# Token features' sines as float32r high and low parts, and four edits that go with it

## The chip, the cores and the metric

The kernel runs on one core of a Trainium2 chip. The metric is the device time of one execution in microseconds. Before the change three runs took 2463.66, 2465.01 and 2466.85 us (median 2465.01).

## What is computed

For 8 batches of 512 tokens, each token has 3 channels of 192 numbers. Every number is multiplied by 2 pi and by six frequencies; sines and cosines of that are the features, and one matrix turns the 6912 features of a token into a row of 192. 32 text rows are appended, then one attention block (12 heads of 64) and one soft mixture of experts follow, each behind a layer norm and added to its input.

```python
xb = 2.0 * jnp.pi * xyz[..., None] * freq_bands
feat = jnp.concatenate([jnp.sin(xb), jnp.cos(xb)], axis=-1).reshape(b, n, -1)
h = jnp.einsum('bnf,of->bno', feat, W)
h = jnp.concatenate([h, txt], axis=1)
h = h + attention(layernorm(h))
h = h + soft_moe(layernorm(h))
```

## The kernel before, in words

Three phases follow each other: tokens (`tok_phase`), attention (`attn_phase`) and experts (`ffn_phase`). All rows `h` stay in SBUF. The change lies in the token phase and at the opening of attention.

**Token phase.** The 576 numbers of a token are cut into four chunks of 128 partitions and one of 64; the last chunk holds its 64 rows twice, so that one half serves as sines and the other as cosines (`c` = 0 to 4 in the code). A *unit* is one chunk and two of the six frequencies, so 1024 columns (2 frequencies x 512 tokens); a batch has 15 units (`NU`). The engines pass units on through three slots (`SLOTS`):

- VectorE (DVE) multiplies x by the frequency and adds a large constant (line 246, two instructions of 512 columns), subtracts the constant again (line 249, 1024 columns) so that a whole number is left, multiplies once more and takes the whole number off (line 257, two of 512), and forms the absolute value (line 262; line 265 in the last chunk).
- ScalarE (ACT) takes the sine of the turn (line 295) and, from the absolute value, the cosine (line 298); in the last chunk one Sin does both (line 302). `copy_out` (line 311) moves the four sums of a batch from PSUM to `h`.
- TensorE (PE) adds up, for each of four tiles of 128 tokens, 54 fp32 products of 128x128 features by 128x192 weights (line 358). Each fp32 product appears in the trace as two passes.
- GpSimd (POOL) meanwhile splits the weights of the expert phase into float32r high and low parts, 1024 columns at a time: load, copy to float32r (line 204), subtract (line 206), and two stores to device memory. Each of the eight pieces waits for the stores of the one before. At the end of the phase POOL also forms the low parts of the q,k,v weights (lines 219 and 222), from one staging tile that SyncE (SP) loads twice.

Each engine's program is written out in order; semaphores (`Tally`, a count for each batch) tie them. A matmul in the float32r type is one pass; a float32r operand has fewer bits than fp32, so where fp32's precision is wanted the kernel adds products of high and low parts.

After unit 13 of the last batch PE transposes the normalised rows of batch 0 (`lead_rows`), which DVE, POOL and ACT prepare (`ln.whole`); unit 14 and the first q and k products follow.

**Opening of attention.** The order of each engine's steps is a list (`ATTN_ORDER`): S is a score product, V a value product, Q a q or k product, T a transpose of probabilities, P probabilities times values. In every batch S0.0 stands before V0 on PE, and the other Vs stand between scores. S0.0 needs q and k rearranged by DMAs (`stack`). The output weights `at_wo` are awaited by PE before the first listed step.

Of the kernel before, what the change touches and what calls it, by code (L numbers as in the profile page):

```python
# [33 lines left out]
CH = 5  # L34
# [12 lines left out]
FM = FH // P  # L47

# [34 lines left out]
class Lead:  # L83


    def __init__(self, nc, ctx, sem, h, rows):
# [3 lines left out]
        with ExitStack() as turns:  # L90
            def later(name, shape):
# [6 lines left out]
                     (("kept_phi0h", ES), ("kept_phi0l", ES), ("kept_phi1s", ES),  # L98
# [6 lines left out]
        self.w_in = [sem(f"at_w_in{i}") for i in range(2)]  # L105
        self.w_hi, self.w_lo = sem("at_w_hi"), sem("at_w_lo")
# [10 lines left out]
def tok_phase(nc, sem, h, lead, aps):  # L117
# [3 lines left out]
    NU = CH * 3  # L121
    SLOTS = 3

    made = [0]
    for u in range(NU):
        made.append(made[-1] + (2 if u // 3 < CH - 1 else 1))
    with ExitStack() as ctx:
        def sb(name, shape, dt=F32):
            return ctx.enter_context(nc.sbuf_tensor(name, shape, dt))
        w = sb("tok_w", [P, NKU, D])  # L130
        freq = sb("tok_freq", [P, BANDS])
        x = sb("tok_x", [P, CH, NX])
        shifted = sb("tok_shifted", [P, 2, NX])
        whole = sb("tok_whole", [P, 2, NX])
        turn = sb("tok_turn", [P, SLOTS, 2, NX])
        absturn = sb("tok_absturn", [P, SLOTS, 2, NX])
        feat = sb("tok_feat", [P, SLOTS, 2, 2, NX])
        sc = sb("tok_sc", [P, 3])
        stage = sb("at_stage", [P, W3])
# [12 lines left out]
        shifted_ok = Tally(sem("tok_shifted_ok"), 2 * NU)  # L152
        whole_ok = Tally(sem("tok_whole_ok"), NU)
        turn_ok = Tally(sem("tok_turn_ok"), 2 * NU)
        abs_ok = Tally(sem("tok_abs_ok"), NU)
        feat_ok = Tally(sem("tok_feat_ok"), made[-1])
# [3 lines left out]
        block = ctx.enter_context(nc.Block())  # L160

        @block.sync
        def _(sp):
# [4 lines left out]
            for c in range(CH):  # L168
                sp.dma_start(x[:, c, :], x_d[0, c]).then_inc(x_in[c].sem, 16)
                k0, k1 = 2 * BANDS * c, min(2 * BANDS * (c + 1), NKU)  # L170
                sp.dma_start(w[:, k0:k1, :].rearrange("p k n -> p (k n)"), w_d[:, k0 * D:k1 * D]).then_inc(w_in[c], 16)
            sp.dma_start(h[0:NT, NTILE - 1:NB * NTILE:NTILE, :],
                         txt_d.rearrange("b n d -> n b d")).then_inc(txt_in, 16)
            sp.dma_start(stage[:, :], w0_d).then_inc(lead.w_in[0], 16)
# [7 lines left out]
            sp.wait_ge(lead.w_lo, 1)  # L182
            sp.dma_start(stage[:, :], w1_d).then_inc(lead.w_in[1], 16)
# [3 lines left out]
        def _(pool):  # L187
            pool.memset(rows.ident[:, :], 0.0).then_inc(rows.ident_ok, 1)
# [7 lines left out]
            pieces = [(phi0_d, "phi0", 0), (phi1_d, "phi1", 0)]  # L196
            pieces += [(src, name, c) for src, name in ((w1a_d, "w0"), (w1b_d, "w1")) for c in range(0, NE * FH, ES)]
            for i, (src, name, c) in enumerate(pieces):
                cols = slice(c, c + ES)
                if i:  # L200
                    pool.wait_ge(lead.kept_ok, 32 * i)
                pool.dma_start(part[:, :], src[:, cols]).then_inc(part_in, 16)
                pool.wait_ge(part_in, 16 * (i + 1))
                pool.tensor_copy(part_h[:, :], part[:, :]).then_inc(part_done, 1)
                pool.wait_ge(part_done, 2 * i + 1)
                pool.tensor_tensor(part_l[:, :], part[:, :], part_h[:, :].bitcast(F32),
                                   ALU.subtract).then_inc(part_done, 1)
                pool.wait_ge(part_done, 2 * i + 2)
                if name.endswith("0"):
                    dsts = [(lead.kept["kept_%sh" % name][:, cols], part_h[:, :]),  # L210
                            (lead.kept["kept_%sl" % name][:, cols], part_l[:, :])]
                else:
                    both = lead.kept["kept_%ss" % name]
                    dsts = [(both[0:D1, cols], part_h[0:D1, :]), (both[D1:P, cols], part_l[D1:P, :])]
                for dst, piece in dsts:
                    pool.dma_start(dst, piece).then_inc(lead.kept_ok, 16)

            pool.wait_ge(lead.w_hi, 1)
            pool.tensor_tensor(lead.w0l[:, :], stage[:, :], lead.w0h[:, :].bitcast(F32),
                               ALU.subtract).then_inc(lead.w_lo, 1)  # L220
            pool.wait_ge(lead.w_hi, 2)
            pool.tensor_tensor(lead.w1l[:, :], stage[:, :], lead.w1h[:, :].bitcast(F32),
                               ALU.subtract).then_inc(lead.w_lo, 1)
# [3 lines left out]
        def _(dve):  # L227
            for s in (x_used, shifted_ok, whole_ok, turn_ok, abs_ok):
                s.start(dve)

            dve.memset(sc[0:D1, 0:1], TWO_PI)
            dve.memset(sc[D1:P, 0:1], -TWO_PI)
# [3 lines left out]
            dve.wait_ge(f_in, 16)  # L236
            with dve.Fori(0, NB) as b:
                for u in range(NU):
                    c, jp, s = u // 3, u % 3, u % SLOTS
                    if jp == 0:  # L240
                        x_in[c].wait(dve, b, 16)

                    turn_ok.wait(dve, b, 2 * u)
                    for jj in range(2):
                        j = 2 * jp + jj
                        dve.tensor_scalar(shifted[:, jj, :], x[:, c, :], freq[:, j:j + 1], MAGIC,
                                          ALU.mult, ALU.add).then_inc(shifted_ok.sem, 1)
# [1266 lines left out]
```

## Time and profile before

| | |
|---|---|
| profiled execution | 2465.73 us |
| its span, first to last instruction | 2463.8 us |
| PE busy | 2333.4 us, 95% |
| DVE busy | 1758.8 us, 71% |
| ACT busy | 1438.6 us, 58% |
| POOL busy | 296.2 us, 12% |
| token products (line 358) | 3456 passes, 570.5 us busy |
| first q,k product starts | 593.25 us |

Busy time is the time in which an engine has an instruction under way. Matmuls are pipelined, so the distance from one start to the next says more than a duration. Times of rows count from the start of the span.

### The profile page before, as it was taken

The page shows a single profiled execution, that of the slowest core. Times are in us where ns is not written, and L with a number is a line of the kernel's source. Part 1 is how long each engine was busy: PE and PEld are TensorE (multiplying, and loading weights), DVE is VectorE, ACT ScalarE, POOL GpSimd, SP SyncE. Part 2 cuts the span into 40 slices and gives each one's busy share as a digit, 9 for nine tenths or more (in the row PEclk, how much of TensorE's full clock was granted, in tenths as well). Part 3 has the DMA queues.
Part 4 walks back from the last instruction along what each step waited for, and adds up shares of the span by engine and source line. Part 5 has one row for each costly group of instructions (what it writes and reads, how often), then busy time and mean ns, then how long its engine had stood idle before and what let it go on. Part 6 is the DMA issues. An engine that isn't in the chain of part 4 may idle for free. (4 is left out here: it accounts for less than half of the span.)

```text
span 2463.8 us, 44044 instructions
## 1 busy us (share of the span) xinstructions
PE 2333.4 (95%) x15802; PEld 2191.1 (89%) x15802; DVE 1758.8 (71%) x3187; ACT 1438.6 (58%) x2958; POOL 296.2 (12%) x410
## 2 busy tenths in 40 slices
PE   8899999998999999999999999999899999999999
PEld 8899999997898989989898998988697798789788
DVE  9999888895787877787787778778636535644643
ACT  4344344452787777777777777777635435434542
POOL 3400000011011111111111111111201001000100
PEclk9899999998999999999999999999999999999999
DMA  6300000001322323222222322234100000000000
GB/s 220 111 21 17 21 17 17 21 24 43 71 53 66 71 48 71 51 67 57 64 68 48 70 57 61 57 71 137 72 6 2 7 7 0 7 7 0 7 7 7
DMA packets 70206, 112.56 MB, mean 46 GB/s; under 512 B 24896, under 2 KB 29632, under 8 KB 68672
## 3 DMA queue, kind: packets, MB, share of 16 engines
q1 hardware_dynamic: 67136, 100.40, 15.9%
q0 software_dynamic: 2944, 10.49, 1.4%
q8 instruction: 78, 1.28, 0.2%
q14 instruction: 48, 0.39, 0.1%
HBM read 32.78 MB, written 9.63 MB: 17 GB/s over the span
## 5 line engine op out<-in xcount | busy, mean ns | idle before, releaser
L358 PE MATMUL tok_acc<-tok_w,tok_feat 128*128 128x192 f32 x3456 | 570.5, 329 | 20.7 <-ACT tok_feat L295 10.0
L358 PEld LDWEIGHTS tok_acc<-tok_w,tok_feat 128*128 128x128 f32 x3456 | 568.1, 192 | 22.6 <-issue 10.2
L752 ACT ACTIVATE at_pt_h<-at_bank 128x512 fp32r<-128x512 f32 (+2 forms) x576 | 303.8, 542 | 105.2 <-PE at_bank L952 66.6
L829 DVE TENSOR_REDUCE at_negmax<-at_slot 128x1 f32<-128x544 f32 (+1 forms) x432 | 308.7, 717 | 67.1 <-PE at_slot L931 52.6
L836 DVE TENSOR_TENSOR at_pt_l<-at_bank,at_pt_h 128x512 fp32r<-128x512 f32 (+1 forms) x432 | 281.1, 655 | 79.1 <-ACT at_pt_h L752 75.4
L952 PE MATMUL at_bank<-ident,at_prob 128*128 128x128 f32 (+1 forms) x1920 | 289.1, 274 | 28.1 <-DVE at_pt_h L836 18.0
L745 ACT ACTIVATE at_prob<-at_slot,at_negmax 128x544 f32<-128x544 f32 x384 | 272.4, 710 | 44.7 <-DVE at_negmax L829 41.3
L709 POOL TENSOR_TENSOR h<-at_scaled,h 128x192 f32<-128x192 f32 (+1 forms) x288 | 162.8, 593 | 942.4 <-issue 942.4
L964 PE MATMUL at_o<-at_pt_h,at_v_s 128*128 128x272 f32 x960 | 264.5, 309 | 0.0
L952 PEld LDWEIGHTS at_bank<-ident,at_prob 128*128 128x128 f32 (+1 forms) x1920 | 210.4, 131 | 57.2 <-issue 47.7
L930 PE MATMUL at_slot<-at_k_s,at_q_s 128*128 128x272 f32 x768 | 228.0, 316 | 30.4 <-ACT at_prob L745 16.8
L295 ACT ACTIVATE tok_feat<-tok_turn 128x1024 f32<-128x1024 f32 x96 | 101.6, 1058 | 239.1 <-PE tok_acc L358 183.7
L931 PE MATMUL at_slot<-at_k_z,at_q_s 128*128 128x272 f32 x768 | 207.1, 288 | 0.0
L257 DVE SCALAR_TENSOR_TENSOR tok_turn<-tok_x,tok_freq,tok_whole 128x512 f32<-128x512 f32 x240 | 181.0, 795 | 36.4 <-ACT tok_feat L298 16.6
L967 PE MATMUL at_o<-at_pt_l,at_v_s 128*128 128x272 f32 x768 | 204.3, 288 | 0.0
L930 PEld LDWEIGHTS at_slot<-at_k_s,at_q_s 128*128 128x128 f32 x768 | 145.0, 189 | 41.8 <-ACT at_prob L745 25.1
L964 PEld LDWEIGHTS at_o<-at_pt_h,at_v_s 128*128 128x128 f32 x960 | 174.4, 188 | 4.0 <-DVE at_pt_h L836 1.3
L984 PE MATMUL at_slot<-at_wo,at_o_s 128*128 128x192 f32 x768 | 142.6, 329 | 6.4 <-ACT at_o_s L756 6.4
L931 PEld LDWEIGHTS at_slot<-at_k_z,at_q_s 128*128 128x128 f32 x768 | 145.4, 189 | 0.0
L967 PEld LDWEIGHTS at_o<-at_pt_l,at_v_s 128*128 128x128 f32 x768 | 145.1, 189 | 0.0
L1238 ACT ACTIVATE ff_hid<-ff_slot,ff_b 128x256 f32<-128x256 f32 x192 | 73.6, 482 | 110.0 <-PE ff_slot L1354 110.0
L984 PEld LDWEIGHTS at_slot<-at_wo,at_o_s 128*128 128x128 f32 x768 | 122.7, 190 | 10.5 <-issue 8.0
(193 smaller groups left out, 4574.7 us busy)
## 6 DMA issues: line engine op xcount, KB each, us to landing
at_k_s<-at_qk_h SPq DMA_DIRECT2D x192, 136.0 KB, 2.4
at_q_s<-at_qk_h SPq DMA_DIRECT2D x96, 136.0 KB, 2.4
at_q_s<-at_q_l SPq DMA_DIRECT2D x96, 136.0 KB, 2.4
at_k_z<-at_k_l SPq DMA_DIRECT2D x96, 136.0 KB, 2.4
tok_x<-in_x_dram SPq DMA_DIRECT2D x40, 256.0 KB, 2.6
tok_w<-in_w_tok_dram SPq DMA_DIRECT2D x4, 1152.0 KB, 10.4
out_dram<-h SPq DMA_DIRECT2D x8, 384.0 KB, 2.7
at_stage<-in_w_qkv_dram SPq DMA_DIRECT2D x2, 1152.0 KB, 13.9
```

The lines of the kernel that those rows point to most:

```text
L257: dve.scalar_tensor_tensor(turn[:, s, jj, :], x[:, c, :], freq[:, j:j + 1], whole[:, jj, :], ALU.mult, ALU.subtract).then_inc(turn_ok.sem, 1)
L358: last = pe.matmul(acc[t][:, 0:D], feat[:, s, kind, jj, t * P:(t + 1) * P], w[:, k, :], start=(k == 0), stop=(k == NKU - 1))
L745: act.activation(dst.rearrange("p (a n) -> p a n", a=2), slot_view(b, step, tq, HALF), ACT.Exp, bias=negmax[0:tq, n, i:i + 1], accum_out=r ...
L752: last = act.activation(dst, src, ACT.Copy)
L829: dve.tensor_reduce(negmax[0:tq, n, i:i + 1], slot_view(b, step, tq, HALF), AXXY, ALU.max, negate=True).then_inc(max_ok.sem, 1)
L836: last = dve.tensor_tensor(dst, src, high.bitcast(F32), ALU.subtract)
L930: pe.matmul(slot[0:tq, a, 0:HALF], q_s[:, par, e, q], k_s[:, par, e, k], start=True, stop=False)
L931: last = pe.matmul(slot[0:tq, a, 0:HALF], q_s[:, par, e, q], k_z[:, par, e, k], start=False, stop=True)
L952: last = pe.transpose(bank[0:kw, t * P:(t + 1) * P], prob[:, n % 2, t, (i - 1) * P:(i - 1) * P + kw], ident[:, :])
L964: last = pe.matmul(o_ps[:, a, 0:HALF], v_s[:, t, n, :], pt_h[:, t, q], start=(t == 0), stop=(t == NTILE - 1))
L967: last = pe.matmul(o_ps[:, a, 0:HALF], v_s[:, t, n, :], pt_l[:, t, q], start=False, stop=False)
L984: last = pe.matmul(dst, o_s[:, rows], wo[:, n, :], start=True, stop=True)
```

## The change

- **Weights.** The sine weights are split by POOL at the start of the program, one chunk at a time (`w_part`, 6 x 192 columns), into `[high | low]` pairs of 384 columns. They lie in the tiles that later hold the q,k,v weights (`lead.w0h` to `lead.w1l`), chunk `c` in the c-th of these. The cosine and mixed weights stay fp32 and are loaded as before.
- **Features.** ACT multiplies x by the frequency (`scale_x`, one unit ahead, two buffers). DVE adds the large constant, then forms the negative turn in one instruction, and the absolute value. ACT takes the sine twice, once into fp32 (`whole_sin`) and once into float32r (`sin_h`); DVE subtracts them into `sin_l`, one unit later.
- **Products.** In the first four chunks, `sin_h` by `[high | low]` (384 columns), the cosine in fp32 (192), `sin_l` by high (192 columns, float32r). The sums in PSUM have two halves of 192, which DVE adds into `h` (`add_halves`, in place of ACT's `copy_out`), after two units of the next batch.
- **Other splits.** The q,k,v weights are split like the expert weights and go through device memory: 14 pieces instead of 8, piece i after batch `i * 6 // 14` is added up. SP loads each of the four tiles back once PE is done with the sine weights in it, in the last batch.
- **Attention.** In batch 0 the five value steps come ahead of all others on all engines.

The diff, cut:

```diff
+KEPT = 14
+SIN = (CH - 1) * BANDS
...
+        w_hl = [t[:, :].rearrange("p (k n) -> p k n", n=2 * D) for t in (lead.w0h, lead.w0l, lead.w1h, lead.w1l)]
...
 # sync
-            sp.wait_ge(lead.w_lo, 1)
-            sp.dma_start(stage[:, :], w1_d).then_inc(lead.w_in[1], 16)
+            sp.wait_ge(lead.kept_ok, 32 * KEPT)
+            for c, (dst, name) in enumerate(((lead.w0h, "a0h"), (lead.w0l, "a0l"), (lead.w1h, "a1h"), (lead.w1l, "a1l"))):
+                feat_used.wait(sp, NB - 1, 3 * (c + 1))
+                sp.dma_start(dst[:, :].bitcast(F32), lead.kept["kept_" + name].bitcast(F32)).then_inc(lead.w_in, 16)
...
 # gpsimd
+            for c in range(CH - 1):
+                if c:
+                    pool.wait_ge(w_split, 2 * c)
+                pool.dma_start(w_part[:, :, :].rearrange("p k n -> p (k n)"),
+                               w_d[:, 2 * c * BANDS * D:(2 * c + 1) * BANDS * D]).then_inc(w_part_in, 16)
+                pool.wait_ge(w_part_in, 16 * (c + 1))
+                pool.tensor_copy(w_hl[c][:, :, 0:D], w_part[:, :, :]).then_inc(w_split, 1)
+                pool.wait_ge(w_split, 2 * c + 1)
+                pool.tensor_tensor(w_hl[c][:, :, D:2 * D], w_part[:, :, :], w_hl[c][:, :, 0:D].bitcast(F32),
+                                   ALU.subtract).then_inc(w_split, 1)
...
+            pieces = [(src, name, c, min(ES, W3 - c)) for src, name in ((w0_d, "a0"), (w1_d, "a1"))
+                      for c in range(0, W3, ES)]
...
+                acc_out.wait(pool, i * 6 // KEPT, 4)
...
 # vector
+                    xf_ok.wait(dve, b, 2 * u + 2)
+                    turn_ok.wait(dve, b, u)
+                    dve.tensor_scalar(shifted[:, :, :], xf[:, u % 2, :, :], MAGIC, None,
+                                      ALU.add).then_inc(shifted_ok.sem, 1)
+                    shifted_ok.wait(dve, b, u + 1)
...
+                    dve.scalar_tensor_tensor(turn[:, s, :, :], shifted[:, :, :], MAGIC, xf[:, u % 2, :, :],
+                                             ALU.subtract, ALU.subtract).then_inc(turn_ok.sem, 1)
...
+                    if 0 < u <= NS3:
+                        r = (u - 1) % SLOTS
+                        feat_used.wait(dve, b, u - 1 - SLOTS + 1)
+                        whole_ok.wait(dve, b, u)
+                        feat_ok.wait(dve, b, made[u - 1] + 1)
+                        dve.tensor_tensor(sin_l[:, r, :, :], whole_sin[:, (u - 1) % 2, :, :],
+                                          sin_h[:, r, :, :].bitcast(F32), ALU.subtract).then_inc(low_ok.sem, 1)
+            def add_halves(b):
+                for t in range(4):
+                    if t < 3:
+                        acc_ok.wait(dve, b, t + 1)
+                    else:
+                        feat_used.wait(dve, b, NU)
+                    dve.tensor_reduce(token_rows(b, t), acc[t][:, 0:2 * D].rearrange("p (a n) -> p n a", a=2), AXX,
+                                      ALU.add).then_inc(acc_out.sem, 1)
...
 # scalar
+            def scale_x(b, u):
...
+                turn_ok.wait(act, b, u - 1 if u else 0)
+                for jj in range(2):
+                    j = 2 * jp + jj
+                    last = act.activation(xf[:, u % 2, jj, :], x[:, c, :], ACT.Copy, scale=freq[:, j:j + 1])
...
+                        turn_ok.wait(act, b, u + 1)
+                        low_ok.wait(act, b, u - 1)
+                        act.activation(whole_sin[:, u % 2, :, :], turn[:, s, :, :], ACT.Sin,
+                                       scale=-TWO_PI).then_inc(whole_ok.sem, 1)
+                        feat_used.wait(act, b, u - SLOTS + 1)
+                        act.activation(sin_h[:, s, :, :], turn[:, s, :, :], ACT.Sin,
+                                       scale=-TWO_PI).then_inc(feat_ok.sem, 1)
...
 # tensor
+                            pe.matmul(acc[t][:, 0:2 * D], sin_h[:, s, jj, cols], w_hl[c][:, k, :],
+                                      start=(u == 0 and jj == 0), stop=False)
...
+                        last = pe.matmul(acc[t][:, 0:D], feat[:, s, jj, cols], w[:, 2 * u + jj, :],
+                                         start=False, stop=end)
...
+                        low_ok.wait(pe, b, u + 1)
+                        for jj, t, cols in tiles:
+                            last = pe.matmul(acc[t][:, 0:D], sin_l[:, s, jj, cols], w_hl[c][:, u % 3 * 2 + jj, 0:D],
+                                             start=False, stop=False)
...
 # attn_program
+    values = [(("V", t), 0) for t in range(NTILE)]
+    opening = values + [step for step in steps if step not in values]
+    return [(step, b + off) for b in range(-1, NB) for step, off in (opening if b == 0 else steps)
...
```

## Rows read from the trace of the kernel before

**Rows 1.** Page, part 1: each engine's busy us, share of the span, instructions.

```profile
PE 2333.4 (95%) x15802; PEld 2191.1 (89%) x15802; DVE 1758.8 (71%) x3187; ACT 1438.6 (58%) x2958; POOL 296.2 (12%) x410
```

**Rows 2.** Stretch table: length, busy us of PE, PEld, DVE, ACT, POOL; clock; DMA.

```profile
240.00:320.00 80.00, 80.00 (x494) 79.83 (x493) 71.40 (x105) 33.81 (x35) 0.00 (x0) 1.00 0.07 20
```

**Rows 3.** Timeline of PE, 593 to 617 us: start, us taken, what, count.

```profile
593.25 0.37 PE L913 MATMUL at_slot<-at_x0h,at_w0h 128*128 128x272 f32 x1 [1.12 <-PEq L127]
...
595.72 0.29 PE L913 MATMUL at_slot<-at_x1s,at_w1l 128*128 128x272 f32 x1
...
615.03 0.34 PE L899 MATMUL at_o<-at_w0h,at_x0h 128*128 128x384 f32 x1
...
616.62 0.34 PE L899 MATMUL at_o<-at_w1l,at_x1s 128*128 128x384 f32 x1
```

**Rows 4.** Groups by line, whole program: count, busy us, mean ns, idle before.

```profile
L815 DVE TENSOR_TENSOR at_v_s<-at_bank,at_v_s 128x384 fp32r<-128x384 f32 x32 | 16.2, 547 | 1.4 <-ACT at_v_s L730 0.8
...
L204 POOL CAST kept_part_h<-kept_part 128x1024 fp32r<-128x1024 f32 x8 | 12.0, 1502 | 32.7 <-DMA kept_part<-in_phi_dram 13.4 <-DMA kept_part<-in_w1a_dram 9.7 <-DMA kept_part<-in_w1b_dram 9.6
...
L206 POOL TENSOR_TENSOR kept_part_l<-kept_part,kept_part_h 128x1024 fp32r<-128x1024 f32 x8 | 21.1, 2638 | 0.7
...
L1354 PE MATMUL ff_slot<-ff_s0h,ff_w0h 128*128 128x256 f32 x192 | 56.9, 296 | 0.0
```

**Rows 5.** Groups by line and form, 400 to 480 us.

```profile
L262 DVE SCALAR_TENSOR_TENSOR tok_absturn<-tok_turn 128x1024 f32<-128x1024 f32 x14 | 17.1, 1225 | 0.5
...
L298 ACT ACTIVATE tok_feat<-tok_absturn,tok_sc 128x1024 f32<-128x1024 f32 x14 | 15.9, 1133 | 0.0
...
L295 ACT ACTIVATE tok_feat<-tok_turn 128x1024 f32<-128x1024 f32 x14 | 14.8, 1057 | 35.8 <-PE tok_acc L358 34.2 <-DVE tok_turn L257 1.4
...
L249 DVE TENSOR_SCALAR tok_whole<-tok_shifted 128x1024 f32<-128x1024 f32 x17 | 11.8, 694 | 0.6
```

**Rows 6.** Timeline of DVE and POOL, 15 to 103 us.

```profile
15.49 0.88 DVE L246 TENSOR_SCALAR tok_shifted<-tok_x,tok_freq 128x512 f32<-128x512 f32 x2
...
19.80 0.88 DVE L246 TENSOR_SCALAR tok_shifted<-tok_x,tok_freq 128x512 f32<-128x512 f32 x2
...
32.76 3.75 DVE L246 TENSOR_SCALAR tok_shifted<-tok_x,tok_freq 128x512 f32<-128x512 f32 x2
...
33.82 2.40 POOL L206 TENSOR_TENSOR kept_part_l<-kept_part,kept_part_h 128x1024 fp32r<-128x1024 f32 x1
...
102.64 3.27 DVE L262 SCALAR_TENSOR_TENSOR tok_absturn<-tok_turn 128x1024 f32<-128x1024 f32 x1
```

**Rows 7.** Timeline of PE, 60 to 110 us.

```profile
95.90 14.32 PE L358 MATMUL tok_acc<-tok_w,tok_feat 128*128 128x192 f32 x71 [7.16 <-ACT h L311]
```

**Rows 8.** Table by stretches, 96 to 100 us.

```profile
96.00:100.00 4.00, 4.00 (x13) 4.00 (x14) 3.84 (x6) 2.72 (x5) 0.57 (x1) 0.50 0.42 136
```

**Rows 9.** DMA issues, 0 to 700 us: count, KB each, median us to landing.

```profile
kept_part<-in_phi_dram POOLq DMA_DIRECT2D x2, 512.0 KB, 7.3
...
at_wo<-in_w_o_dram SPq DMA_DIRECT2D x1, 1152.0 KB, 6.9
```

**Rows 10.** Waits, 0 to 595 us: us in total, times, longest.

```profile
PE tok_acc L358 <- ACT tok_feat L295: 10.0, 1, 10.0
```

**Rows 11.** Timeline, all engines, 578 to 627 us.

```profile
578.73 1.39 DVE L400 BATCH_NORM_STATS2 ln_stats<-h 128x6 f32<-128x192 f32 x5
...
582.26 2.64 DVE L419 TENSOR_SCALAR hn<-h,ln_mv,ln_rstd 128x192 f32<-128x192 f32 x10 [1.80 <-POOL ln_rstd L413]
...
588.27 1.25 PE L341 MATMUL at_slot<-ident,hn 128*128 128x128 f32 x10
...
592.88 0.34 SPq L644 DMA_DIRECT2D at_wo<-in_w_o_dram  x1
...
606.94 0.56 PE L930 MATMUL at_slot<-at_k_s,at_q_s 128*128 128x272 f32 x1 [10.93 <-DMA at_k_z<-at_k_l]
...
626.98 0.39 PE L930 MATMUL at_slot<-at_k_s,at_q_s 128*128 128x272 f32 x1 [1.41 <-ACT at_prob L745]
```

More of the change, by code:

```diff
@@ L200, in _ @@
+            pieces += [(phi0_d, "phi0", 0, ES), (phi1_d, "phi1", 0, ES)]
+            pieces += [(src, name, c, ES) for src, name in ((w1a_d, "w0"), (w1b_d, "w1"))
+                       for c in range(0, NE * FH, ES)]
+            for i, (src, name, c, wide) in enumerate(pieces):
+                cols = slice(c, c + wide)
+                acc_out.wait(pool, i * 6 // KEPT, 4)
                 if i:
                     pool.wait_ge(lead.kept_ok, 32 * i)
[L202 removed]
+                pool.dma_start(part[:, 0:wide], src[:, cols]).then_inc(part_in, 16)
@@ L280, in _ @@
                               ALU.subtract).then_inc(lead.tr_l.sem, 1)
+            add_halves(NB - 1)
         @block.scalar
         def _(act):
+            x_used.start(act)
+            xf_ok.start(act)
+            whole_ok.start(act)
             feat_ok.start(act)
-            acc_out.start(act)
-            act.wait_ge(const_ok, 1)
-            def units(b, some):
-                for u in some:
-                    c, s = u // 3, u % SLOTS
-                    feat_used.wait(act, b, u - SLOTS + 1)
-                    if c < CH - 1:
-                        turn_ok.wait(act, b, 2 * u + 2)
-                        act.activation(feat[:, s, 0, :, :], turn[:, s, :, :], ACT.Sin,
-                                       scale=TWO_PI).then_inc(feat_ok.sem, 1)
+            act.wait_ge(f_in, 16)
@@ L303, in units @@
                                        scale=sc[:, 0:1]).then_inc(feat_ok.sem, 1)
-            def copy_out(b):
-                for t in range(4):
-                    if t < 3:
-                        acc_ok.wait(act, b, t + 1)
-                    else:
-                        feat_used.wait(act, b, NU)
-                    act.activation(h[:, bass.ds(b * NTILE + t, 1), :].rearrange("p o d -> p (o d)"),
-                                   acc[t][:, 0:D], ACT.Copy).then_inc(acc_out.sem, 1)
+            scale_x(0, 0)
@@ L318, in _ @@
                 units(b + 1, range(2))
-                copy_out(b)
-            act.wait_ge(lead.w_in[0], 16)
-            act.activation(lead.w0h[:, :], stage[:, :], ACT.Copy).then_inc(lead.w_hi, 1)
-            units(NB - 1, range(2, 8))
-            act.wait_ge(lead.w_in[1], 16)
-            act.activation(lead.w1h[:, :], stage[:, :], ACT.Copy).then_inc(lead.w_hi, 1)
-            units(NB - 1, range(8, NU))
+            units(NB - 1, range(2, NU), True)
             for m in range(2):
```

158 lines of the change are left out of this document (79 added, 79 removed).

## The prediction

> **What bounds the kernel now.** Four views, in this order. The page's engine shares show TensorE (PE) at 95% of the span, and nothing else near it [rows 1]. The table by stretches shows the same of the token phase alone: from 240 to 320 us PE is busy for all 80 us, VectorE (DVE) for 71.4, ScalarE (ACT) for 33.8, GpSimd (POOL) for none [rows 2]. So in the quiet batches PE sets the pace and DVE stands 11% behind it. The timelines give distances from start to start, which busy times can't, since matmuls overlap [rows 3]; the groups by line give the prices of DVE's and ACT's instructions [rows 4, 5].
>
> One token product (128x128 by 128x192, fp32) is two passes. 494 passes in 80 us [rows 2] make 0.162 us a pass and 0.324 a product. A batch has 54 products for each of 4 tiles: 216 x 0.324 = 70.0 us. Eight batches are 560 us; the phase ends at 593.25, where the first q,k product starts [rows 3], so some 33 us are start, tail and the POOL stretch (below).
>
> **Part 1, PE.** The 24 cosine groups of channels 0 to 3 and the 6 mixed ones stay at 0.324. Each of the 24 sine products becomes two float32r products: a wide one (384 columns) and a narrow one (192). The wide one has a row: nine steps from 615.03 to 616.62 are 0.177 us each [rows 3]. The narrow one has none: every float32r product in the trace has 256 columns or more, the narrowest being line 1354's [rows 4]. Bounds: from below, the line through 384 columns (0.177) and 272 (19 steps from 593.25 to 595.72, 0.130 [rows 3]) has a slope of 0.00042 us a column, which gives 0.097 at 192. From above, the fp32 row of the very same shape, 0.324. Nearest in type is the first, nearest in shape the second. I take 0.097, because the two float32r widths lie on a line whose slope is one column a cycle at the granted 2.4 GHz, and keep 0.324 as a rival. A batch of PE is then 96 x (0.177 + 0.097 + 0.324) + 24 x 0.324 = 57.4 + 7.8 = 65.2 us, 4.8 less than now.
>
> The Trainium skill (TensorE: Matmul & The Clock Gate, Back-to-back issue gap) puts the warm gap at columns / 2.4 + 2.5 ns, which is 82 ns at 192. At 384 columns it would be 162 where the row has 177, so the measurement stands; by the page a batch of PE would be 96 x 0.03 = 2.8 us shorter, which only the two batches that PE paces would show.
>
> **Part 2, DVE.** In a sine unit it loses both multiplications by the frequency and gets the low part. Now: one 0.69 (add, 1024 columns, as line 249's subtract), one `turn` and one `absturn` of 1.22 each (as line 262: two SBUF inputs, 1024 columns), and the low part, another two-input instruction of 1024 columns, 1.22 [rows 5]. That is 4.35; today's unit takes 4.31 from start to start (15.49 to 19.80) [rows 6]. Self-waits add between nothing and 0.12; I take 4.40. A unit of the last channel has no low part: 3.25. `add_halves` replaces ACT's `copy_out` by four reductions of 384 PSUM columns, 0.55 each by the 384-column row of line 815 [rows 4]: 2.2. A batch: 12 x 4.40 + 3 x 3.25 + 2.2 = 64.8 us. So DVE and PE are level, and what used to be hidden behind PE on DVE no longer is.
>
> **Part 3, ACT.** A sine unit gets two Copies of 512 columns and a second Sin. A Copy lies between half of the 1.06 us Sin of 1024 columns and 0.8 (fixed cost, scale by an operand); with 0.7 the unit is 2 x 0.7 + 2 x 1.06 + 1.13 = 4.65 [rows 5], a last-channel unit 1.4 + 1.13 = 2.5, a batch 63.3 with no overlap counted. ACT fits beneath the other two, but with 2 us to spare.
>
> **Part 4, POOL, and what it takes from DVE.** This decides the sum. While a POOL tensor instruction runs, DVE stands: the pair of 0.88 us takes 3.75 at 32.76, through POOL's 2.40 from 33.82, and an `absturn` of 1.22 takes 3.27 at 102.64 [rows 6]. I count the loss at 2.75 for each 1024-column piece (2.87 at 32.76; at 102.64 it is 2.05 and part of the instruction before). Before, eight pieces (POOL 1.50 + 2.64 each [rows 4]) cost DVE 22 us, which left PE waiting only around 85 to 96 us; one such wait was 7.2 us, and PE then ran four microseconds at half clock [rows 7, 8]. After, there are 14 pieces, two of them of a quarter's width: 12 x 2.75 + 2 x 0.7 = 34.4 us, in batches 1 to 6 (3, 2, 2, 3, 2, 2), all on the engine that is now level with PE. The four splits of the sine weights (1152 columns, 3.1 each) fall into batch 0. The two long subtractions of the q,k,v weights (lines 219 and 222) go, but were covered by PE.
>
> The Trainium skill (SBUF — State Buffer, Who interferes with whom) says that a DVE instruction with two SBUF inputs, or in a two-port mode, is blocked for the whole of a GpSimd instruction that reads SBUF, and the reverse. By that a piece costs its full 4.14 us instead of 2.75; the rows lie below, since a DVE instruction already under way finishes beside POOL. That is rival B.
>
> **Part 5, start, tail and the q,k,v weights.** The first wide product waits for the first split: the 512 KB piece landed in 7.3 us [rows 9], 576 KB then take 8.2, plus POOL's 4.14 x 1.125 = 4.7 and 0.8 until issue: 13.7 us, where PE now starts at 10 [rows 10]. The next splits each take about 12 us against 14 for PE's three units, so they keep ahead. At the end DVE is no longer early: its layer norm took 6.2 us (578.73 to 584.90) [rows 11], and PE reaches the transposes after ACT's last activation and unit 13, 1.2 + 2.6 later, so it waits some 2.4. The weights' reload from device memory is cut to units: the last of four starts when the units of channel 3 are used; three units of 2.6, the transposes of 1.25 [rows 11] and the wait follow, 11 us, against 6.9 for a transfer of the same size [rows 9]. Hidden; uncovered it would cost up to 7. SP takes no other work past that point but `at_wo`, behind it.
>
> **Part 6, values ahead.** After the q,k products at 596.0 PE stands 10.9 us for the stacking DMAs, till 606.94 [rows 11]. The five value groups (10 products of 0.177: 1.8 each at full clock, 3.5 at half) move there in batch 0. They need `at_wo`, issued at 592.88 [rows 11] and landed 6.9 later [rows 9], so they run from 599.8 to between 608.6 and 612. The scores' first step comes 2 to 5 us later, but of the 20.0 us from 606.94 to 626.98 [rows 11] some 9 to 12 go. I take 6 us, out of 4 to 9.
>
> **The sum.** Start 13.7. Batch 0: PE 65.2, with about 3 lost to the splits: 82. Batches 1 to 6 by DVE: 6 x 64.8 + 34.4 = 423: 505. Batch 7 by PE: 65.2: 570. Hand-overs (PE's first product waits for a reduction), 0.4 x 8 = 3: 573. Tail: 2.4 + 1.25 + 1.1 = 4.8: 578. I say 580, since engines so level lose a little to each other; now 593.25. So 13 us less, and 6 less for the values: 19. The profiled execution took 2465.73, 0.7 above the median 2465.01; off the median this is **2446 us**. With 0.04 us more or less a DVE instruction the phase moves by some 12 us either way, so the forecast's own range is 2430 to 2460.
>
> **Rivals.**
> - **C, slower: the narrow float32r product costs what fp32 does (0.324).** For it: no float32r row has under 256 columns [rows 4], and the only price of this shape in the trace is fp32's [rows 2]. Against it: the straight line through the two widths. PE's batch is then 96 x (0.177 + 0.324 + 0.324) + 7.8 = 87.0; 13.7 + 696 + 4.8 + 3 = 717, 124 later, less 6: **2583 us**. It decides from about 0.17 us a product, where PE's batch reaches 72 and the values' gain is used up.
> - **D: the narrow product costs one fp32 pass (0.162).** PE's batch is 71.4, level with DVE in the POOL batches: about 2464.
> - **B: POOL's pieces block DVE in full.** 1.4 us more for each of 12 pieces and 4 splits is 22 us, of which some 5 fall where PE waits anyway: about 2463.
> - **E: the values ahead give nothing,** because the scores are held by their reductions and exponentials all the same. Against it: they wait on PE's value groups in that stretch. About 2452.
>
> **Chances.** As summed 0.57, B 0.13, C 0.18, D 0.05, E 0.07. The range leaves out C and thin tails: 2424 to 2484. A difference under 0.2% (5 us) can't be told from none here. Faster by more: 0.52 + 0.03 + 0.06 = 0.61; slower by more: C, and 0.03 of B and D, 0.21; the rest, 0.18, is the same.
>
> **What would show it.** The distance between narrow products (0.097, 0.162 or 0.324) settles A, C and D. DVE should be busy over 95% of batches 1 to 6, a batch there taking about 70 us, and batch 7 about 66. PE's idle time before the wide product should be put down to DVE's reduction or low part. The five value groups should stand before the first score product, and PE's wait for the stacking shrink to a few microseconds. The forecast is wrong if PE has no idle time in batches 1 to 6, if ACT is the engine without idle time, or if the step to the first q,k product comes after 593.

## The result, and the profile after

The changed kernel takes **2455.56 us** (median of six runs, 2452.97 to 2455.79) against 2465.05 for the kernel before in the same session: a ratio of 0.9958, 95% interval 0.9946 to 0.9971. That is faster by 0.4%, inside the range (2424 to 2484) and 9.6 us above the 2446 forecast. The profiled span fell by 10.0 us, from 2463.8 to 2453.8.

The page's first part, after:

```profile
PE 2315.9 (94%) x15802; PEld 2166.9 (88%) x15802; DVE 1770.2 (72%) x2954; ACT 1663.0 (68%) x3261; POOL 341.1 (14%) x450
```

Against [rows 1] PE loses 17.5 us of work, DVE gains 11, ACT 224 and POOL 45. The share of PE is lower: something else now makes it wait. The stretch table of the kernel after (length, busy us of PE, PEld, DVE, ACT, POOL, then clock and DMA) says where:

```profile
14.00:90.00 76.00, 69.88 (x433) 68.81 (x432) 73.28 (x63) 61.91 (x74) 17.95 (x13) 1.00 0.16 52
240.00:320.00 80.00, 79.64 (x513) 78.58 (x512) 76.99 (x71) 68.46 (x81) 14.99 (x13) 1.00 0.20 59
320.00:400.00 80.00, 75.11 (x465) 73.99 (x465) 77.15 (x67) 62.52 (x75) 21.66 (x18) 0.96 0.26 82
```

From 240 to 320 us DVE is busy for 77.0 of 80 us where [rows 2] had 71.4; PE, which had no idle time there, has some, and from 320 to 400 it has 4.9 us and a clock of 0.96. The waits of PE, 60 to 560 us (us in total, times, longest), name the engine:

```profile
PE tok_acc L403 <- DVE h L295: 10.9, 6, 3.9
PE tok_acc L417 <- DVE tok_sin_l L286: 1.0, 1, 1.0
```

All but one are the wait of a batch's first wide product for DVE's reductions of the batch before.

PE's timeline after shows the new unit:

```profile
561.08 1.59 PE L403 MATMUL tok_acc<-at_w1l,tok_sin_h 128*128 128x384 f32 x8
562.51 2.76 PE L410 MATMUL tok_acc<-tok_w,tok_feat 128*128 128x192 f32 x16
564.97 1.17 PE L417 MATMUL tok_acc<-at_w1l,tok_sin_l 128*128 128x192 f32 x8
565.31 0.83 PE L417 MATMUL tok_acc<-at_w1l,tok_sin_l 128*128 128x192 f32 x6
565.98 1.59 PE L403 MATMUL tok_acc<-at_w1l,tok_sin_h 128*128 128x384 f32 x8
```

From start to start, eight wide products take 1.43 us (561.08 to 562.51), which is 0.179 each, the cosine's sixteen passes 2.46, and eight narrow products 1.01. At the border of two groups these records shift against each other: the first narrow product starts 0.03 us after the last cosine pass, and the second one 0.22 us after the first. Within the groups the steps are even: 0.162 us a cosine pass, as before, and **0.111** a narrow product (the row with six of them, from 565.31 to 565.98). A sine unit is 4.90 us.

Starts of the eight batches (first wide product in this timeline) are 13.54, 89.64, 160.38, 230.36, 298.38, 371.24, 441.21 and 511.23; the first q,k product, which stood at 593.25 [rows 3], is at 581.74. Set against the forecast's sum:

| stretch | forecast, us | measured, us |
|---|---|---|
| start | 13.7 | 13.54 |
| batch 0 | 65.2 + 3 | 76.10 |
| batches 1 to 6 | 423 and most of 3 for hand-overs | 421.59 |
| batch 7 and tail, to the first q,k product | 65.2 + 4.8 | 70.51 |
| reserve | 2 | |
| first q,k product | 580 | 581.74 |
| from there to the end of the span | 6 less than 1870.6 | 1872.1 |

So the token phase gained 11.5 us of the forecast's 13, and the values' move, which was to gain 6, lost 1.5 in this execution. The opening of the attention in the timeline after:

```profile
581.74 0.36 PE L969 MATMUL at_slot<-at_x0h,at_w0h 128*128 128x272 f32 x1 [1.78 <-PEq L131]
...
586.84 0.41 PE L955 MATMUL at_o<-at_w0h,at_x0h 128*128 128x384 f32 x1 [2.35 <-POOL at_o_s L752]
...
596.79 0.29 PE L986 MATMUL at_slot<-at_k_s,at_q_s 128*128 128x272 f32 x1
...
598.73 2.03 DVE L871 TENSOR_TENSOR at_v_s<-at_o,at_v_s 32x384 fp32r<-32x384 f32 x4 [2.01 <-ACT at_v_s L786]
600.80 0.72 DVE L885 TENSOR_REDUCE at_negmax<-at_slot 128x1 f32<-128x544 f32 x1
...
601.56 0.71 ACT L801 ACTIVATE at_prob<-at_slot,at_negmax 128x544 f32<-128x544 f32 x1 [1.55 <-DVE at_negmax L885]
...
602.41 0.39 PE L986 MATMUL at_slot<-at_k_s,at_q_s 128*128 128x272 f32 x1 [3.71 <-ACT at_prob L801]
...
603.69 0.59 PE L986 MATMUL at_slot<-at_k_s,at_q_s 128*128 128x272 f32 x1 [0.25 <-DVE at_q_l L878]
...
613.93 0.60 PE L986 MATMUL at_slot<-at_k_s,at_q_s 128*128 128x272 f32 x1 [1.41 <-ACT at_prob L801]
```

The profile puts the wait ahead of the first value (586.84) down to a memset of POOL, but the last of these ended at 586.49. PE also waits there for `at_wo`, which was issued at 581.38 and landed 5.4 us later, at 586.8. The first score moved up by 10.2 us (606.94 to 596.79, [rows 11]). The second follows 5.6 us later: the first one's reduction (600.80) stands on DVE behind the fifth value's four low parts (598.73), the exponential at 601.56 behind that, and both slots are taken. The next scores come 1.3 to 1.5 us apart. S1.1, at 626.98 before, is at 613.93: 13.1 us earlier, of which 11.5 were already there at the q,k products; at the first output product (639.73 before, 628.29 after) the lead is 11.4, so the rest is gone again. And the stretch table of the same place shows PE's clock at half for some 17 us:

```profile
600.00:605.00 5.00, 2.30 (x8) 1.67 (x8) 2.85 (x5) 2.02 (x6) 0.00 (x0) 0.77 0.05 11
605.00:610.00 5.00, 4.13 (x15) 3.20 (x15) 2.77 (x4) 2.52 (x8) 0.00 (x0) 0.50 0.47 108
...
615.00:620.00 5.00, 5.00 (x25) 4.88 (x25) 2.95 (x7) 2.85 (x7) 0.00 (x0) 0.52 0.61 139
```

### The profile page after: what moved, and what is told of

It reads as the page before. It is cut to its first block and busy times, and to the rows that moved or that the text cites. A ratio compares the mean times of both kernels' runs of the same rounds, so it can differ in the third digit from the quotient of the medians.

```text
span 2453.8 us, 44592 instructions
## 1 busy us (share of the span) xinstructions
PE 2315.9 (94%) x15802; PEld 2166.9 (88%) x15802; DVE 1770.2 (72%) x2954; ACT 1663.0 (68%) x3261; POOL 341.1 (14%) x450
## 5 line engine op out<-in xcount | busy, mean ns | idle before, releaser
L410 PE MATMUL tok_acc<-tok_w,tok_feat 128*128 128x192 f32 x1920 | 334.1, 329 | 0.0
L410 PEld LDWEIGHTS tok_acc<-tok_w,tok_feat 128*128 128x128 f32 x1920 | 320.8, 192 | 0.0
L1008 PEld LDWEIGHTS at_bank<-ident,at_prob 128*128 128x128 f32 (+1 forms) x1920 | 211.4, 132 | 55.8 <-issue 46.6
L271 DVE SCALAR_TENSOR_TENSOR tok_turn<-tok_shifted,tok_xf 128x1024 f32<-128x1024 f32 x120 | 159.6, 1330 | 13.6
L333 ACT ACTIVATE tok_xf<-tok_x,tok_freq 128x512 f32<-128x512 f32 x240 | 158.4, 708 | 5.8 <-DVE tok_turn L271 5.8
L350 ACT ACTIVATE tok_whole_sin<-tok_turn 128x1024 f32<-128x1024 f32 x96 | 101.3, 1055 | 54.6 <-DVE tok_turn L271 46.8
```

The source lines that it names most:

```text
L410: last = pe.matmul(acc[t][:, 0:D], feat[:, s, jj, cols], w[:, 2 * u + jj, :], start=False, stop=end)
L1008: last = pe.transpose(bank[0:kw, t * P:(t + 1) * P], prob[:, n % 2, t, (i - 1) * P:(i - 1) * P + kw], ident[:, :])
```

## Experiments

All times are medians, set beside 2455.56 us for the changed kernel and 2465 to 2466 for the kernel before, which ran along each time. A kernel's parts are placed by their distance from its first q,k product, since the token phase shifts them.

### 1. The values in their old order

```diff
-     ... for step, off in (opening if b == 0 else steps)
+     ... for step, off in steps
```

> The changed kernel with the attention steps of batch 0 back in their old order (values among the scores); all else as changed. Theory: moving the values gained nothing, since PE then waits 3.7 us for the first exponential and runs some 18 us at half clock; so this kernel takes the same as the changed one, 2454 to 2457. Rival: the move did give the 6 us forecast and they were lost later; then this one takes 2461 or more.

Measured: 2455.30 us (2452.39 to 2456.79), ratio 0.9959 [0.9946, 0.9972]. Without the move the time is the same. From the first q,k product to the end it is 1870.2 us (span 2453.4 less 583.17), against 1872.1 with the move and 1870.6 before. The other kernels below that keep the changed kernel's opening lie between 1870.0 and 1872.1 (experiments 2 to 6), so the 1.5 us are within what this stretch varies by. In the old order PE waits 10.9 us for the stacking, as before, but then the values fill the intervals between the scores, and the clock is back at 1.00 after 605 us. The stretch table of this kernel:

```profile
600.00:605.00 5.00, 5.00 (x30) 5.00 (x29) 2.59 (x5) 2.70 (x5) 0.00 (x0) 0.87 0.01 2
605.00:610.00 5.00, 4.42 (x27) 3.89 (x26) 3.09 (x6) 4.02 (x10) 0.00 (x0) 1.00 0.24 56
```

### 2 and 3. The narrow product's width

```diff
- pe.matmul(acc[t][:, 0:D], sin_l[...], w_hl[c][:, ..., 0:D], ...)
+ pe.matmul(acc[t][:, 0:256], sin_l[...], w_hl[c][:, ..., 0:256], ...)
```

> The changed kernel with the narrow product (sine low part) widened from 192 to 256 columns, so that it also adds low part by low part in 64 columns. Theory: a float32r product below 256 columns pays extra (0.126 us at 192, where the line through wider ones gives 0.097), and at 256 it costs 0.119 as in the expert phase; then PE's sine unit drops from 4.90 to about 4.84 us and the kernel takes 2450 to 2455. Rival: the 0.126 is a fixed extra of 0.03 on top of a rate of one column a cycle; then 256 columns cost 0.153, the unit takes 5.1, and the kernel 2465 to 2475.

Measured: 2456.22 us (2452.45 to 2459.33), ratio 0.9961 [0.9947, 0.9974]: no gain. The step between two narrow products of 256 columns is 0.118 us, as expected, but that of 192 columns is 0.111 and not 0.126, which was the mean of a group with its border. The sine unit takes 4.94 us instead of 4.90. The idea that a float32r product is slowed below 256 columns fell.

The second kernel gives the four sine weights different widths (extra or missing columns change the sums that are formed, not the order of work):

```diff
+ pe.matmul(acc[t][:, 0:(256, 224, 160, 128)[c]], ...)
```

> The changed kernel with the narrow product of chunks 0, 1, 2 and 3 at 256, 224, 160 and 128 columns (parts of the sums are then wrong or missing; only distances between products are read). If there is a floor independent of the columns below 256: 0.119, 0.126, 0.126, 0.126 us. If the rate is slower below 256 (1.5 cycles a column): 0.119, 0.147, 0.105, 0.084. If it is a fixed extra of 0.03 below 256: 0.119, 0.140, 0.113, 0.099.

Measured, in one execution: 2453.59 us. In its timeline the last six products of a narrow group, up to the wide group behind it, give the price; the widest and the narrowest:

```profile
516.25 0.88 PE L417 MATMUL tok_acc<-at_w0h,tok_sin_l 128*128 128x256 f32 x6
516.96 1.56 PE L403 MATMUL tok_acc<-at_w0h,tok_sin_h 128*128 128x384 f32 x8
...
560.37 0.83 PE L417 MATMUL tok_acc<-at_w1l,tok_sin_l 128*128 128x128 f32 x6
561.04 1.62 PE L403 MATMUL tok_acc<-at_w1l,tok_sin_h 128*128 128x384 f32 x8
```

That is 0.118 us a product at 256 columns (516.25 to 516.96) and 0.111 at 128; 224 and 160 columns, in the same timeline, take 0.111 too, as 192 do in the changed kernel. A whole sine unit takes 4.94 us with 256 columns and 4.89 to 4.90 with 224, 160 or 128. Half the columns save 0.04 us a unit, where the slope of the forecast's line (0.00042 us a column) would save 0.43. So there is a floor of 0.111 us a product, and 192 columns lie on it. What sets it, the load of each product's 128 x 128 weights or something else, was not separated.

### 4. The pieces without POOL's tensor work

Copy and subtraction of the 14 pieces are left out; the transfers stay, and both halves are stored unsplit.

```diff
- pool.tensor_copy(part_h[:, 0:wide], part[:, 0:wide])
- pool.tensor_tensor(part_l[:, 0:wide], part[:, 0:wide], part_h[:, 0:wide].bitcast(F32), ALU.subtract)
```

> The changed kernel with the copy and the subtraction of the 14 weight pieces left out (each piece is stored unsplit, twice, so the products of q, k, v and of the experts are wrong); transfers and the four first splits stay. Theory: batches 1 to 6 are paced by DVE, which POOL's tensor work stops; without it a batch takes PE's 66.6 us instead of 70 to 73, and the kernel 2430 to 2440. Rival: PE paces them anyhow and the loss lies in the hand-over between batches; then less than 5 us go, 2451 or more.

Measured: 2438.88 us (2437.05 to 2439.79), ratio 0.9890 [0.9875, 0.9905]: 16.7 us less. Of all PE's waits from 60 to 560 us one is left, at the end of batch 0:

```profile
PE tok_acc L398 <- DVE h L290: 2.2, 1, 2.2
```

Batches 2 to 6 then take 67.52 us each, on PE's own pace. POOL's tensor work, by way of DVE, sets batches 1 to 6 of the changed kernel.

### 5. The copy alone

```diff
- pool.tensor_tensor(part_l[:, 0:wide], part[:, 0:wide], part_h[:, 0:wide].bitcast(F32), ALU.subtract)
```

> POOL still copies each of the 14 pieces to its high part (1.0 to 1.1 us), the subtraction (3.1 us) is left out, and the high part is stored twice. Theory (DVE's loss goes with POOL's tensor time, 2.75 us for 4.1 to 4.2 us of it): the copy takes about 0.7 us a piece from DVE, 1.6 us a batch, which goes into DVE's slack of 3 us against PE; time within 1 us of the kernel without both, 2438 to 2440. Rival (the copy alone stops DVE as long as the subtraction, since each stop costs a wait for the instruction under way): 2446 to 2452.

Measured: 2440.84 us (2438.53 to 2442.44), ratio 0.9902 [0.9887, 0.9917], 2.0 us above the kernel without both, with overlapping intervals, and 0.8 above the range expected. Batches 2 to 6 take 67.5 us here as there: the copy's loss does vanish in DVE's slack. What each part takes from DVE is read from the mean of DVE's groups (mean ns of one, before the last bar), 90 to 510 us, in three kernels. The changed kernel, with POOL's two groups:

```profile
L271 DVE SCALAR_TENSOR_TENSOR tok_turn<-tok_shifted,tok_xf 128x1024 f32<-128x1024 f32 x90 | 118.3, 1315 | 11.2
L286 DVE TENSOR_TENSOR tok_sin_l<-tok_whole_sin,tok_sin_h 128x1024 fp32r<-128x1024 f32 x72 | 97.2, 1350 | 0.2
L275 DVE SCALAR_TENSOR_TENSOR tok_absturn<-tok_turn 128x1024 f32<-128x1024 f32 x72 | 96.5, 1341 | 2.5
L265 DVE TENSOR_SCALAR tok_shifted<-tok_xf 128x1024 f32<-128x1024 f32 x90 | 71.9, 798 | 1.7 <-ACT tok_xf L333 1.5
...
L235 POOL TENSOR_TENSOR kept_part_l<-kept_part,kept_part_h 128x1024 fp32r<-128x1024 f32 x12 | 37.2, 3103 | 1.0
L233 POOL CAST kept_part_h<-kept_part 128x1024 fp32r<-128x1024 f32 x12 | 15.1, 1259 | 41.8 <-DMA kept_part<-in_w_qkv_dram 14.0 <-DMA kept_part<-in_w1b_dram 10.8 <-DMA kept_part<-in_w1a_dram 10.3
```

The copy alone:

```profile
L268 DVE SCALAR_TENSOR_TENSOR tok_turn<-tok_shifted,tok_xf 128x1024 f32<-128x1024 f32 x93 | 117.1, 1260 | 11.3
L283 DVE TENSOR_TENSOR tok_sin_l<-tok_whole_sin,tok_sin_h 128x1024 fp32r<-128x1024 f32 x75 | 93.3, 1244 | 0.2
L272 DVE SCALAR_TENSOR_TENSOR tok_absturn<-tok_turn 128x1024 f32<-128x1024 f32 x75 | 92.7, 1236 | 2.6
L262 DVE TENSOR_SCALAR tok_shifted<-tok_xf 128x1024 f32<-128x1024 f32 x94 | 68.3, 726 | 12.1 <-ACT tok_xf L330 11.9
```

And the kernel of experiment 6, in which POOL does no tensor work in this stretch:

```profile
L268 DVE SCALAR_TENSOR_TENSOR tok_turn<-tok_shifted,tok_xf 128x1024 f32<-128x1024 f32 x93 | 114.0, 1225 | 11.3
L272 DVE SCALAR_TENSOR_TENSOR tok_absturn<-tok_turn 128x1024 f32<-128x1024 f32 x75 | 91.9, 1225 | 2.6
L283 DVE TENSOR_TENSOR tok_sin_l<-tok_whole_sin,tok_sin_h 128x1024 fp32r<-128x1024 f32 x75 | 91.4, 1219 | 0.2
L262 DVE TENSOR_SCALAR tok_shifted<-tok_xf 128x1024 f32<-128x1024 f32 x93 | 64.0, 688 | 8.3 <-ACT tok_xf L336 8.1
```

Mean above the undisturbed mean, times count: 90 x 90 + 131 x 72 + 116 x 72 + 110 x 90 ns = 35.8 us lost in the changed kernel; 35 x 93 + 25 x 75 + 11 x 75 + 38 x 94 = 9.5 us with the copy alone. POOL's 1024-column instructions took 52.3 us in the first (37.2 + 15.1), and the four of 256 columns 4.8: DVE lost 0.63 of that. The twelve long copies alone cost 0.8 us each, the subtractions the rest. Stops don't have one price; the loss goes with POOL's time.

### 6. The splits on ACT and DVE

POOL only issues the pieces' transfers. ACT copies and DVE subtracts, two pieces in each of batches 0 to 6; POOL's wait for a finished batch ahead of each piece goes, so that the first pieces come earlier.

```diff
 # POOL, ahead of each piece
- acc_out.wait(pool, i * 6 // KEPT, 4)
 # ACT, units 7 and 12
+ part_ok.wait(act, b, 1 + (u == 12))
+ act.activation(part_h[:, :], part[:, :], ACT.Copy).then_inc(part_h_ok.sem, 1)
 # DVE, units 9 and 14
+ part_h_ok.wait(dve, b, 1 + (u == 14))
+ dve.tensor_tensor(part_l[:, :], part[:, :], part_h[:, :].bitcast(F32), ALU.subtract).then_inc(part_done, 1)
```

> The 14 pieces' splits leave POOL: it still issues their transfers, but the copy to the high part is made on ACT (units 7 and 12 of each of batches 0 to 6) and the subtraction on DVE (units 9 and 14), two pieces a batch. Theory (batches 1 to 6 are set by DVE, of whose time POOL's tensor instructions take 2.75 us a piece, and PE at 66.6 us is the floor): DVE then has 63.6 + 2 x 1.22 = 66.0 us a batch, ACT 63.3 + 2 x 1.1 = 65.5, both under PE's 66.6, so that batches 1 to 6 take 66.6 to 67.2: 2439 to 2445, close to the 2438.9 of the kernel that leaves the pieces' split out. Rival (ACT and DVE so near to PE that any added wait between them shows): 2448 to 2456.

Measured: **2442.11 us** (2440.52 to 2442.84), ratio 0.9904 [0.9889, 0.9919]. The interval lies wholly below that of the changed kernel: 13.4 us less than it, 23.6 less than before. Five batches take 67.5 us, batch 0 takes 2.1 more (78.2) since pieces now fall into it. In the stretch table PE has no idle time to speak of again, with DVE and ACT close beneath:

```profile
240.00:320.00 80.00, 79.93 (x514) 79.07 (x513) 75.98 (x76) 72.29 (x87) 3.26 (x6) 1.00 0.18 52
```

The batch is 67.5 and not the 66.6 of 12 x 4.90 + 3 x 2.6. The timeline of a hand-over in this kernel shows the difference:

```profile
430.57 1.95 DVE L296 TENSOR_REDUCE h<-tok_acc 128x384 f32 x4
...
431.18 2.54 PE L409 MATMUL tok_acc<-at_w0h,tok_sin_h 128*128 128x384 f32 x8
```

There is no wait and the clock is 1.00, but eight wide products take 2.4 us where they take 1.43 within a batch: the first four follow the four reductions at their pace, 0.47 us apart.

### 7. A score ahead of the last value

```diff
+ first = [(("S", 0, 0), 0)]
+ opening = values[:4] + first + values[4:] + [step for step in steps if step not in values + first]
```

> The opening of the first batch's attention becomes V0 to V3, S0.0, V4 and the rest, on all three engines. Theory (the values gained nothing because the first score's reduction stands on DVE behind the fifth value's low parts, 2.03 us, so that S0.1 starts 3.7 us after PE ran dry, and PE then ran at half clock to about 620): with the score ahead of the fifth value the reduction comes about 3.5 us earlier, S0.1 follows without a long gap, PE keeps its clock; 2449 to 2453, the changed kernel being at 2455.6. Rival (the scores' rate here is set by two slots, reductions and exponentials, whatever the order; 1.4 us per score): the same time, 2454.5 to 2456.5.

Measured: 2454.08 us (2452.36 to 2455.43), ratio 0.9952 [0.9939, 0.9966]; by the time alone neither theory is told from the other. The timeline shows why there was little to gain:

```profile
600.70 0.29 PE L987 MATMUL at_slot<-at_k_s,at_q_s 128*128 128x272 f32 x1
...
604.23 0.39 PE L987 MATMUL at_slot<-at_k_s,at_q_s 128*128 128x272 f32 x1 [2.87 <-DVE at_q_l L879]
...
603.45 0.72 DVE L879 SCALAR_TENSOR_TENSOR at_q_l<-at_slot,at_qk_h 128x544 fp32r<-128x544 f32 x1
```

S0.1 comes 3.6 us after S0.0 instead of 5.6, but now the fifth value's low parts stand ahead of q's low part (603.45), and the next score waits 2.9 us for that. The clock still falls to 0.50 from 605 to 615.

### 8 and 9. Filling PE's gaps

Extra products, whose results nobody reads, keep PE busy: 20 behind the first Q1.0, and in the second kernel four more behind each of S0.1 to S1.0. They use a bank that the values used before, and so wait for the fourth value's low parts (`v_l`).

```diff
+ if filling.get((step, b)):
+     v_l.wait(pe, b, 4)
+ for _ in range(filling.get((step, b), 0)):
+     pe.matmul(banks[0][:, 0:6 * HD], x0h[:, 0:P], w0h[:, 0:6 * HD], start=True, stop=True)
```

> The changed kernel, with 20 extra products of 384 columns (each 0.177 us, into a bank that nobody uses then) behind the first Q1.0, in the 3.7 us in which PE otherwise waits for the first exponential. Theory A (the gap drops the granted clock, and the 18 us at half clock behind it eat what the values' move gave): the clock stays at 1.00 from 600 to 620, and the time falls by 5 us, to 2449 to 2452. Theory B (behind the gap the scores follow each other at 1.45 us, set by a reduction and an exponential per score and two slots; the values had filled those intervals before and now don't, and the clock matters little): 2454 to 2457, the same as the changed kernel.

> As the kernel before this one, and four more such products (0.7 us) behind each of the five scores S0.1 to S1.0, which fill their intervals of 1.45 us (a score takes 0.5 us at full clock). Theory A: the clock stays at 1.00 throughout, 2447 to 2450. Theory B: the intervals between the scores stay at 1.4 to 1.5 us although PE is at full clock; only what follows S1.1 gains: 2452 to 2456.

Measured: 2453.93 us (2449.96 to 2458.45), ratio 0.9952 [0.9938, 0.9965], and 2453.01 us (2450.41 to 2453.44), ratio 0.9946 [0.9933, 0.9960]. The first only put the drop off: the clock was 0.70 from 605 to 610 and 0.50 to 615. In the second it stays at 1.00:

```profile
600.00:605.00 5.00, 4.84 (x30) 4.39 (x29) 3.57 (x7) 2.10 (x4) 0.00 (x0) 1.00 0.00 0
605.00:610.00 5.00, 5.00 (x33) 4.57 (x33) 2.81 (x5) 3.22 (x8) 0.00 (x0) 1.00 0.50 116
```

Its timeline, with the fills at 599.34:

```profile
599.34 3.68 PE L927 MATMUL at_bank<-at_w0h,at_x0h 128*128 128x384 f32 x20
603.19 0.39 PE L996 MATMUL at_slot<-at_k_s,at_q_s 128*128 128x272 f32 x1 [0.16 <-ACT at_prob L801]
...
604.49 0.36 PE L996 MATMUL at_slot<-at_k_s,at_q_s 128*128 128x272 f32 x1
...
612.73 0.39 PE L996 MATMUL at_slot<-at_k_s,at_q_s 128*128 128x272 f32 x1 [1.41 <-ACT at_prob L801]
```

With the clock held, the scores still follow each other at 1.3 to 1.5 us, so theory B is right about these intervals: they are set by reductions, exponentials and two slots. But S1.1 stands 9.5 us behind S0.1 instead of 11.5, and the first output product 42.5 us behind the first q,k product, against 46.6 in the changed kernel and 45.8 in the old order of experiment 1. By these positions the clock cost the move about 4 us, and with the clock held the move gains 3. Kernels with the same opening and no fills fall in line: from the first score to the first output product it is 31.5 us at a mean granted clock of 0.73 in the changed kernel, 31.0 at 0.78 in experiment 6, 29.9 at 0.83 in experiment 4, and 27.7 at 1.00 here. To the end of the span less is left: 1868.5 us from the first q,k product, against 1870.2 in experiment 1. The whole times (2.5 us between medians) agree in sign, but their intervals overlap.

### 10 and 11. Two combinations

The first has the splits of experiment 6, the order of experiment 7, and PE's waits for POOL's nine memsets and for `at_wo` behind the fourth value.

```diff
+ run(steps[:4])
  pe.wait_ge(zero_ok, 9)
  pe.wait_ge(wo_in, 16)
- run(steps)
+ run(steps[4:])
```

> The splits on ACT and DVE as in the kernel before this one, the score ahead of the fifth value, and PE's wait for POOL's nine memsets placed behind the fourth value instead of ahead of the first (2.35 us of idle there). Theory: the three gains add up, 14 + 4 + 2: 2433 to 2441, under the kernel before and the changed one. Rival: the opening takes nothing because its scores' rate is set elsewhere: the same as the kernel with the splits alone, 2439 to 2445.

Measured: 2443.40 us (2437.73 to 2444.84), ratio 0.9904 [0.9889, 0.9919]. The rival held: nothing beyond the splits. The 2.35 us in front of V0 went, and PE waited 3.1 us for the stacking instead.

The second has the splits of experiment 6 and the old order of the opening.

> The pieces' splits on ACT and DVE, and the attention's opening in the order of the kernel before (score first, values between the scores). Theory (moving the values gains nothing, measured once with the splits on POOL): within 2 us of the 2442.1 of the same kernel with the values ahead, 2440 to 2444. Rival (with the token phase ending 12 us earlier the transfer of the stacked k lands relatively later, and the values are needed to cover it): 2447 to 2452.

Measured: 2441.68 us (2440.56 to 2442.70), ratio 0.9903 [0.9888, 0.9919]. The move of the values is worth nothing here either.

## Why the prediction came out as it did

- **PE's price (Part 1).** The fp32 pass (0.162) and the wide product (0.177 against 0.179) were right. The narrow one was mis-sized: 0.097 forecast, 0.111 measured, on a floor that the line through two wider products could not show. A batch is 96 x 0.014 = 1.4 us longer: 12 x 4.90 + 3 x 2.6 = 66.6 instead of 65.2. It cost little, as only batch 7 is paced by PE. Rivals C and D (0.324 and 0.162) fell. The Trainium skill (TensorE: Matmul & The Clock Gate, Back-to-back issue gap) gives the 82 ns at 192 columns for an isolated product, and says itself that at few columns this under-counts a stream of products that each load weights. The trace agrees with that: it has 111 ns, and experiment 3 shows no slope from 224 to 128 columns.
- **DVE and ACT (Parts 2 and 3).** Right in kind, and close in size. A sine unit that POOL doesn't disturb takes 4.35 us in the loop over batches 0 to 6 of the changed kernel, against 4.40:

```profile
252.79 0.69 DVE L265 TENSOR_SCALAR tok_shifted<-tok_xf 128x1024 f32<-128x1024 f32 x1
...
257.14 0.69 DVE L265 TENSOR_SCALAR tok_shifted<-tok_xf 128x1024 f32<-128x1024 f32 x1
```

  An ACT batch, by the means of its groups (30 x 0.708 + 12 x (1.055 + 1.043 + 1.136) + 3 x 1.242), is 63.8 against 63.3.
- **POOL's hold on DVE (Part 4).** Right, and decisive as forecast: 35.8 us lost where 34.4 were summed, DVE busy for 403.8 of 420 us (96%), batches near 70, and experiment 4 shows the cause. Batch by batch, from DVE's first instruction behind the reductions to the same in the next batch, batches 1 to 6 lost 6.6, 5.8, 3.9, 8.7, 5.8 and 5.8 us, and what remains is 64.2 us in each of them, where 64.8 were forecast. So DVE alone gives their length. Rival B fell. The two engines stand in turn:

```profile
305.66 3.23 POOL L235 TENSOR_TENSOR kept_part_l<-kept_part,kept_part_h 128x1024 fp32r<-128x1024 f32 x1
306.69 3.28 DVE L275 SCALAR_TENSOR_TENSOR tok_absturn<-tok_turn 128x1024 f32<-128x1024 f32 x1
```

  POOL's subtraction begins 1 us before DVE's `turn` ends (306.65), and takes 3.23 us where one took 2.40 before the change [rows 6]; DVE's next instruction, of 1.23 us, ends 1.08 us after it. The Trainium skill (SBUF — State Buffer, Who interferes with whom) has, of a DVE instruction with two SBUF inputs and a GpSimd one that reads SBUF, whichever comes second blocked until the first has finished. The trace agrees with that. POOL's time then holds waits of its own, which would be why DVE lost 0.63 of it and not the whole.
- **Batch 0.** Missed by 8 us: 76.1 against 68.2. The sum gave it PE's 65.2 and 3 for the splits, but DVE paces this batch as well: it is busy for 73.3 of 76 us, and its groups lie 9.8 us above their undisturbed means. The phase came out near its forecast all the same, by luck: the 3 us for hand-overs were not needed, since PE's 10.9 us of waits lie beside DVE's work and add nothing to it, nor were the 2 in reserve, and batches 1 to 6 were 1.6 shorter.
- **Start and tail (Part 5).** The start was right in size, and POOL's first split did set it, but through DVE. The split was done at 10.3. While its subtraction ran (7.36 to 10.29), DVE's first `turn` took 3.52 us (7.86 to 11.38) where later ones take 1.23; ACT's first sine waited 1.9 us for that, and PE for the sine, 13.5 us in all (10.0 in [rows 10]). The wait of 2.4 us for the layer norm did not occur: PE was still in its units till the transposes at 576.10, and the norm was done at 573.2. The reload was hidden, as forecast: its last transfer, issued at 571.07, landed 5.6 us later, and PE's last unit ended at 580.0. The last `add_halves` (579.02 to 580.97) was not hidden: no engine begins the next phase before its end (POOL is the first, at 581.25), and PE stood idle for 1.78 us where the sum had the 1.1 of before.
- **The values (Part 6).** This step failed. They did run in the gap, from 586.84, as soon as `at_wo` had landed, as forecast, yet gained nothing: rival E's result. The forecast counted PE's work taken out of the 20 us behind the first score, 9 to 12 of them. From the first score to S1.1 it is 17.1 us after (596.79 to 613.93), so 2.9 went, and 15.2 in the kernel of experiment 9 that holds the clock. Those 20 us were not PE's alone: the scores keep their intervals, with or without values between them, and PE, now waiting there, ran at half clock as well. Experiments 1, 9 and 11 show both halves of this.

The 9.6 us between forecast and result are thus 7.5 from the values and 1.7 from a token phase in which batch 0 and the rest partly made up for each other; the rest is rounding.

## What to carry to other kernels

When a change levels two engines, look at what a third takes from them: here the splits on POOL cost 16.7 us though POOL was 14% busy, and the same work on ACT and DVE, which looked full, cost 3. Moving work out of a chain of short dependent steps gains only if PE sets the pace of that chain; count the reduction, the exponential and the buffers per step first. And a price from a line through wider shapes needs a lower bound of its own: below some width the columns are no longer what is paid.

## What the runs showed of the hardware

- Float32r products with 128 rows, each with its own weights, follow each other every 0.111 us from 128 to 224 columns and every 0.118 at 256.
- DVE lost 0.57 of the time of POOL's tensor instructions for copies alone (9.5 of 16.8 us), and 0.63 for copies and subtractions together (35.8 of 57.1).
- In the opening of attention PE's clock fell to half with no gap over 3.7 us in the records: behind that gap, among scores with a short wait at nearly each, it was 0.50 from 605 to 615 us; with the gaps filled it stayed at 1.00. At the starts of batches it fell behind waits of 2.3, 1.6 and 3.9 us (89.64, 160.38 and 371.24), but not behind one of 2.3 (511.23).
- The evictions of 32 partitions cost what those of 128 do: DVE's four low parts of the fifth value took 2.03 us, two of a full one 1.02.
